# Joined attentions: one quad of scores and one small job a unit on TensorE, then the preceding unit's probabilities

**Profile.** One profiled execution on the slowest core, in us unless ns is written; L12 is line 12 of the kernel. 1 busy time (PEld: TensorE's weight loads), 2 busy tenths in 40 slices (PEclk: granted clock), 3 DMA queues, 4 the chain that ended last, 5 costly groups with the idle time before them and its releaser, 6 DMA issues. The chain is left out here.

```text
span 2286.2 us, 37790 instructions
## 1 busy us (share of the span) xinstructions
PE 1602.2 (70%) x9274; PEld 1056.0 (46%) x9275; DVE 1385.5 (61%) x4509; ACT 804.2 (35%) x1710; POOL 677.8 (30%) x903
## 2 busy tenths in 40 slices
PE   5979997499999447656555555655645356999990
PEld 4855554467776323333333332333333153666660
DVE  2544444444444443988888979798999814444435
ACT  1224443111111013646464656464656421111110
POOL 1321111023223112333435252525262411232221
PEclk9999999599999757767677777786856577999995
DMA  7300000300101250000000000000020051111103
GB/s 269 123 10 10 9 9 1 134 30 32 34 33 32 64 175 1 6 1 6 1 5 0 5 0 5 0 5 0 5 99 13 1 189 37 32 32 34 32 28 113
DMA packets 57858, 92.52 MB, mean 40 GB/s; under 512 B 5968, under 2 KB 47760, under 8 KB 57232
## 3 DMA queue, kind: packets, MB, share of 16 engines
q1 hardware_dynamic: 36592, 57.50, 7.2%
q0 software_dynamic: 7488, 20.46, 2.8%
q10 hardware_dynamic: 13664, 13.38, 1.9%
HBM read 74.81 MB, written 16.52 MB: 40 GB/s over the span
## 5 line engine op out<-in xcount | busy, mean ns | idle before, releaser
L1420 PE MATMUL c_t<-ident,c_prob 128*128 128x128 f32 x512 | 116.0, 367 | 327.6 <-POOL c_prob L1234 321.4
L1234 POOL TENSOR_TENSOR c_prob<-w_up,c_prob 128x512 f32<-128x512 f32 x128 | 162.3, 1268 | 526.9 <-ACT c_prob L1744 526.6
L1874 DVE MATCH_REPLACE8 w_up<-c_top,w_up 128x256 f32<-128x256 f32 x768 | 307.9, 408 | 0.4 <-issue 0.4
L1870 DVE MAX8 c_top<-w_up 128x8 f32<-128x256 f32 x768 | 286.2, 413 | 1.8 <-DVE c_top L1870 1.7
L2295 PE MATMUL e_u<-w_up,e_xgT 128*128 x624 | 285.8, 601 | 1.9 <-DVE e_xgT L2355 1.4
L2345 ACT ACTIVATE e_hid<-e_raw 128x512 f32<-128x512 f32 x156 | 98.3, 630 | 529.8 <-DVE e_raw L2375 529.8
L2316 PE MATMUL e_yb<-w_down,e_hidT 128*128 x1248 | 282.5, 379 | 1.1 <-DVE e_hidT L2363 1.1
L1420 PEld LDWEIGHTS c_t<-ident,c_prob 128*128 128x128 f32 x512 | 74.8, 183 | 394.0 <-POOL c_prob L1234 325.4
L2316 PEld LDWEIGHTS e_yb<-w_down,e_hidT 128*128 128x128 f32 x1248 | 231.2, 190 | 30.7 <-issue 2.5
L2375 DVE TENSOR_TENSOR e_raw<-e_u,r_bias_up 128x512 f32<-128x512 f32 x156 | 107.9, 692 | 147.6 <-PE e_u L2295 147.6
L2295 PEld LDWEIGHTS e_u<-w_up,e_xgT 128*128 128x128 f32 x624 | 114.2, 193 | 118.0 <-issue 118.0
(11 more groups left out here) (312 smaller groups left out, 2854.5 us busy)
## 6 DMA issues: line engine op xcount, KB each, us to landing
w_up<-in_L_up SPq DMA_DIRECT2D x16, 1024.0 KB, 13.3
w_down<-in_L_down SPq DMA_DIRECT2D x16, 1024.0 KB, 12.5
r_bias_up<-in_L_b_up SPq DMA_DIRECT2D x2, 4096.0 KB, 18.6
k_rows<-ys ACTq DMA_DIRECT2D x32, 256.0 KB, 2.8
c_cT<-in_ctxT SPq DMA_DIRECT2D x16, 256.0 KB, 2.7
x_rows<-x_all SPq DMA_DIRECT2D x2, 2048.0 KB, 8.9
x_all<-in_x ACTq DMA_DIRECT2D x1, 2048.0 KB, 13.5
e_bias_down<-in_L_b_down SPq DMA_DIRECT2D x2, 1024.0 KB, 4.5
```

The costliest lines, as they stand in the source:

```text
L1234: nc.gpsimd.tensor_tensor(prob[:, u % 2, :, :], kept[:, u % 2, :, :], prob[:, u % 2, :, :], ALU.subtract).then_inc(c_p_ready, 1)
L1420: last = nc.tensor.transpose(t_bank[:, c:c + P], prob[:, u % 2, h, kt * P:(kt + 1) * P], g.ident[:, :])
L1870: nc.vector.max(top8[:, u % 2, h, r, :], src[h]).then_inc(top_step, 1)
L1874: last = nc.vector.match_replace(rest[:, u % 2, h, :], top8[:, u % 2, h, r, :], src[h], NEG)
```

**Old kernel.**

- time, median of 3 runs: 2289.97 us (2288.04 to 2290.1)
- the profiled execution's own time, and its span: 2288.0 us, 2286.2 us
- VectorE, busy over the span: 1385.5 us (61%)
- TensorE: 1602.2 us (70%)
- ScalarE: 804.2 us (35%)
- GpSimd: 677.8 us (30%)
- maximum of eight (L1870), 1024 instructions: 413 ns each, first at 906.6 us, last at 1818.2 us
- replacement (L1874), 1024 instructions: 408 ns each
- exponential of kept scores (L1736), 256 instructions: 500 ns each

**Task.**

```python
# self attention of layer 1
result = (embeddings @ w_qkv).reshape(b, s, 3, NUM_HEADS, HEAD)
scores = jnp.einsum('bnqd,bnkd->bnqk', q, k) / jnp.sqrt(jnp.float32(h))
ctx = jnp.einsum('bnqk,bnkd->bnqd', jax.nn.softmax(scores, axis=-1), v)
# cross attention of layer 1: only the 32 largest scores of a row count
q = _split_heads(query @ Wq.T + bq, B, Q); k = ...; v = ...
scores = jnp.einsum('bhqd,bhkd->bhqk', q, k) / SCALE
top_scores, top_idx = jax.lax.top_k(scores, 32)
w = jax.nn.softmax(top_scores, axis=-1)
out = jnp.einsum('bhqk,bhqkd->bhqd', w, top_v) @ Wo.T + bo
```

**Patch.** Each list of units is written anew. On TensorE a unit now does at most one quad of scores, then at most one small job, then the gather and the transposition of the preceding unit's probabilities. ScalarE, VectorE and GpSimd follow the same order. `maxT` gets two buffers, one for each half of the heads. The second projection of the cross attention (`c_qk(n, 1)`) moves into the body before, and `c_normalize(i, 0)` into the body after. The arithmetic is unchanged. In the part on TensorE the lines taken out are not shown here; they are those of the kernel before.

```diff
--- before.py
+++ after.py
@@ -1093,7 +1093,7 @@
         pieces = core.sb("s1_pieces", [P, 2 * QT, P], BF16)
-        maxT = core.sb("s1_maxT", [P, 2, S], BF16)
+        maxT = core.sb("s1_maxT", [P, KC, 2, S], BF16)
@@ -1149,7 +1149,7 @@
                 def load(j):
-                    wait_reuse(sp, c_qk_ps, j)
+                    wait_reuse(sp, c_v_ps, j)
@@ -1248,41 +1248,44 @@
                 scale_rows(s_norm, 0)
                 c_take(0)
                 split_maxima(STEP, 0)
+                split_maxima(STEP, 1)
                 pool.wait_ge(bias_ready, 1)
                 def body(i, later, following, third):
+                    n = i + STEP
                     for u in range(UNITS):
                         if u:
                             subtract(i, u - 1)
                         elif later:
                             subtract(i - STEP, UNITS - 1)
-                        if u == 0 and following:
-                            split_maxima(i + STEP, 1)
-                        if u == 1 and third:
-                            s_take(i + 2 * STEP)
-                        if u == 5 and later:
+                        if u == 0 and third:
+                            s_take(n + STEP)
+                        if u == 1 and later:
+                            c_normalize(i - STEP, 0)
+                        if u == 4 and following:
+                            s_normalize(n, 0)
+                        if u == 6 and later:
                             c_normalize(i - STEP, 1)
                         if u == 7 and following:
-                            s_normalize(i + STEP, 0)
-                        if u == 8 and later:
+                            s_normalize(n, 1)
+                        if u == 8 and following:
+                            s_residual(n)
+                        if u == 9 and following:
+                            scale_rows(s_norm, n)
+                        if u == 10 and following:
+                            c_take(n)
+                        if u == 10 and third:
+                            split_maxima(n + STEP, 0)
+                        if u == 11 and later:
                             c_residual(i - STEP)
-                        if u == 9:
-                            if following:
-                                s_normalize(i + STEP, 1)
-                                s_residual(i + STEP)
-                            if later:
-                                scale_rows(c_norm, i - STEP)
-                        if u == 10 and following:
-                            scale_rows(s_norm, i + STEP)
-                        if u == 11 and following:
-                            c_take(i + STEP)
-                        if u == 12:
-                            c_normalize(i, 0)
-                            if third:
-                                split_maxima(i + 2 * STEP, 0)
+                        if u == 12 and later:
+                            scale_rows(c_norm, i - STEP)
+                        if u == 14 and third:
+                            split_maxima(n + STEP, 1)
                 batches(pool, body)
                 subtract(last_base, UNITS - 1)
+                c_normalize(last_base, 0)
                 c_normalize(last_base, 1)
                 c_residual(last_base)
                 scale_rows(c_norm, last_base)
@@ -1365,7 +1368,7 @@
                         rows = slice(32 * j, 32 * j + 32)
-                        nc.tensor.matmul(fold(banks[j][:, :], 2), g.ones16[rows, :], maxT[rows, :, :],
+                        nc.tensor.matmul(fold(banks[j][:, :], 2), g.ones16[rows, :], maxT[rows, m, :, :],
                                          start=False, stop=True).then_inc(s_t_ps, 1)
@@ -1513,115 +1516,141 @@
                 c_turn_x(0)
                 c_qk(0, 0)
                 c_score(0, 0, 0, s_max_ready, STEP + HALF + PAIRS)
+                c_qk(0, 1)
+                pe.wait_ge(c_qk_ready, STEP)
                 turn_maxima(STEP, 0)
+                pe.wait_ge(maxT_ready, STEP + HALF)
                 def body(i, later, following, third):
                     n = i + STEP
                     for u in range(UNITS):
+
+                        if following:
+                            if u == 0:
+                                mirror(n, 0, 0, c_s_read, i)
+                            if u == 1:
+                                mirror(n, 0, 1, s_exp_ready, n)
+                            if u == 2:
+                                c_score(i, 0, 1, s_exp_ready, n + PAIRS)
+                            if u == 3:
+                                mirror(n, 1, 0, c_s_read, i + PAIRS)
+                            if u == 4:
+                                mirror(n, 1, 1, s_exp_ready, n + HALF)
+                            if u == 5:
+                                c_score(i, 1, 0, s_exp_ready, n + HALF + PAIRS)
+                        else:
+                            if u == 2:
+                                c_score(i, 0, 1, c_s_read, i)
+                            if u == 5:
+                                c_score(i, 1, 0, c_s_read, i + PAIRS)
+                        if third:
+                            if u == 6:
+                                s_score(n + STEP, 0, 0, c_s_read, i + HALF)
+                            if u == 8:
+                                s_score(n + STEP, 0, 1, s_max_ready, n + STEP)
+                            if u == 10:
+                                c_score(i, 1, 1, s_max_ready, n + STEP + PAIRS)
+                            if u == 11:
+                                s_score(n + STEP, 1, 0, c_s_read, i + HALF + PAIRS)
+                            if u == 13:
+                                s_score(n + STEP, 1, 1, s_max_ready, n + STEP + HALF)
+                            if u == 15:
+                                c_score(n, 0, 0, s_max_ready, n + STEP + HALF + PAIRS)
+                        else:
+                            if u == 10:
+                                c_score(i, 1, 1, c_s_read, i + HALF)
+                            if u == 15 and following:
+                                c_score(n, 0, 0, c_s_read, i + HALF + PAIRS)
+
+                        if u == 0:
+                            if later:
+                                pe.wait_ge(c_token_ready, i - HALF)
+                            if following:
+                                turn_maxima(n, 1)
+                        if u == 1:
+                            if following:
+                                pe.wait_ge(maxT_ready, n + STEP)
+                            c_v(i)
+                        if u == 2:
+                            pe.wait_ge(c_v_ready, i + STEP)
+                            if third:
+                                s_turn_x(n + STEP)
+                            if following:
+                                s_gather(n, 0)
+                        if u == 3:
+                            if third:
+                                pe.wait_ge(s_xT_ready, n + 2 * STEP)
+                            if following:
+                                s_turn_raw(n, 0)
+                        if u == 4:
+                            if following:
+                                pe.wait_ge(s_token_ready, n + HALF)
+                            if third:
+                                s_qk(n + STEP, 0)
+                        if u == 5:
+                            if third:
+                                pe.wait_ge(s_qk_ready, n + STEP + HALF)
+                            if later:
+                                c_turn_raw(i - STEP, 1)
+                            if following:
+                                s_gather(n, 1)
+                        if u == 6:
+                            if later:
+                                pe.wait_ge(c_token_ready, i)
+                            if following:
+                                s_turn_raw(n, 1)
+                        if u == 7:
+                            if following:
+                                pe.wait_ge(s_token_ready, n + STEP)
+                            if third:
+                                s_v(n + STEP)
+                        if u == 8:
+                            if third:
+                                pe.wait_ge(s_v_ready, n + 2 * STEP)
+                            if later:
+                                turn_context(i - STEP)
+                        if u == 9:
+                            if later:
+                                pe.wait_ge(c_ctxT_ready, i)
+                            if third:
+                                s_qk(n + STEP, 1)
+                        if u == 10:
+                            if third:
+                                pe.wait_ge(s_qk_ready, n + 2 * STEP)
+                            if later:
+                                tail(i - STEP)
+                        if u == 11:
+                            if later:
+                                pe.wait_ge(c_y_ready, i)
```

(151 more changed lines are left out.)

**After the run.** Run time went down by 3.5%.

The changed kernel takes 2209.22 us (median of 4 runs, 2205.88 to 2214.14) against 2290.03 us; the ratio is 0.9647, 95% interval 0.9625 to 0.9669. It is 81 us faster, and the forecast of 2230 us was 21 us too slow, inside its range.

What follows compares the result with a forecast made beforehand. VectorE was taken to set the pace, busy 102.37 of 120 us, with 98.9 us of idle time to win. The terms 40 + 14 + 20 - 14 = 60 us gave 2230 us, range 2202 to 2264.

Steps and rivals of the forecast that it cites:

- VectorE sets the pace and only its idle time, 98.9 us, can be won: Second layer's joined attentions: VectorE is busy 102.37 of 120 us, its selections stay, so only 98.9 us of waits can go.
- The quad of self scores in unit 12 stands behind two jobs and unit 11's probabilities; 40 of 44.7 us come back: VectorE's waits for self-attention scores, up to 7.1 us, one a batch: projecting earlier and quads first win 40 of 44.7 us.
- The residual comes in time: 14 of 17.2 us: VectorE's wait for the residual from GpSimd: its projection now stands ahead of its unit's probabilities, winning 14 of 17.2 us.
- Cross scores are copied earlier: 20 of 37 us: VectorE's waits ahead of a unit's first maximum: cross-score copies move one or two units ahead of their selection, winning 20 us.
- Six quads in a row make ScalarE fall behind by 4 us; 12 us charged: Units 0 to 5: ScalarE needs about 6.4 us a unit against VectorE's 5.8; lag 4 us, mostly buffered, costing 12 us.
- 2 us for the normalization behind the last unit: End of the attention phase: a context normalization that moves behind the last unit was charged as 2 us of new wait.

**Why the prediction was right, and where it was off.**

The main cause, shown: TensorE now does the quad (four score matmuls) and at most one small job of a unit while ScalarE and GpSimd are still making the preceding unit's probabilities, and does not stand for those probabilities first. ScalarE, which works in order, then finds quads and jobs ready, its last exponential of a unit is on time, and VectorE, whose selections set the pace, hardly stops. Between its first and its last selection its idle time fell from 93.6 to 12.3 us, and the kernel from 2290.0 to 2209.2 us.

It takes both halves, the order inside a unit and which job and quad belongs to which unit. With only the transposition of the preceding unit's probabilities moved behind jobs and quads the kernel took 2257.3 us (the kernel before 2296.7 us on that chip). With the new distribution over the units and the transposition first the kernel took 2400.9 us, or 2295.2 us with the score copies a unit later. In both of these the self attention's product of probabilities and values stood behind the transposition, which it did not before, so what the distribution gives with exactly the old order stays open. With both halves the kernel takes 2209.2 us. The new lists of VectorE and GpSimd, and the quad ahead of the job of its unit, are part of the change that no run tried alone. ScalarE's part of the order gives nothing (2207.0 us without it); moving only the small job of the changed kernel, with the self attention's product, behind TensorE's transposition gives 2306.8 us. That ScalarE is now the early one is seen from its last exponential of a unit: it waited for VectorE 64 times and 97.8 us in all before, 116 times and 218.6 us after.

- *VectorE sets the pace and only its idle time, 98.9 us, can be won.* Right. Its busy time is the same (1385.5 and 1384.3 us), the stretch of selections is 80.9 us shorter, and the waits inside it 81.3 us. Of the 98.9 us, 5.3 us lie ahead of the first selection and 10.6 us are idle time at the jumps of VectorE's loop; neither part was won.
- *The quad of self scores in unit 12 stands behind two jobs and unit 11's probabilities; 40 of 44.7 us come back.* Right, 40.7 us, and the 4.0 us that are left lie ahead of the first selection. Each obstacle was taken away alone: with the one projection moved to unit 9 the waits fell to 15.9 us and the kernel took 2259.2 us; with only the order changed, 10.9 us and 2257.3 us (both against 2296.7 us).
- *The residual comes in time: 14 of 17.2 us.* All 17.2 us came back, a term that was too small by 3 us. The new distribution did it: with the order alone 18.5 us remained, with the new distribution, TensorE's transposition first and the copies a unit later 0.9 us.
- *Cross scores are copied earlier: 20 of 37 us.* The size is right, 20.2 us; the reason is only half of it. The wait of about 4 us before unit 8, 20.0 us over five batches, was one for a copy that stood right behind the last exponential of unit 6, and the two jobs of unit 6 held that one back. And copying earlier does harm where the quad is not first: it was most of the loss in the run that took 2400.9 us, and copied a unit later it took 2295.2 us. The prediction named the quad's place as a help and did not see that the earlier copies depend on it.
- *Six quads in a row make ScalarE fall behind by 4 us; 12 us charged.* This is the step that failed, a term that was mis-sized: it cost nothing. VectorE's largest wait in units 1 to 5 after the change is 0.2 us. The forecast added the mean durations of single passes (592 and 503 ns) to 6.4 us a unit, which is right only for a unit with two small passes, and passes that follow each other overlap. In the trace four passes over a quad take 2.04 us, not 2.37, and two take 0.91 us, not 1.01. A unit with one small pass (unit 3 of one batch, from 1145.27 us) takes 4.04 us from the quad's first pass to the turned probabilities and 0.91 us for its last exponential, 4.95 us; unit 2, with two small passes, takes 4.52 + 0.91 = 5.43 us. Both are below VectorE's 5.8 us a unit (5.76 us from the first maximum of unit 4 to that of unit 5). In units 1 to 3 ScalarE even waits 0.4 to 1.1 us for VectorE; only in unit 4, whose job is three passes, does it lag, by about 0.6 us, and it has caught up in the next. The Trainium skill ("ScalarE: Activation LUTs", What ACT_TABLE_LOAD costs) has ScalarE's back-to-back activations overlap by about 93 ns; this trace agrees, with (2.37 - 2.04) / 3 = 0.11 us and 1.01 - 0.91 = 0.10 us.
- *2 us for the normalization behind the last unit.* A second term that came to nothing: the wait at the end of the phase is 20.8 us before and after.

Without those 14 us and with the residual in full the sum would have been 77 us, against 81 measured. The granted clock of TensorE, 0.73 before and 0.77 after over 960 to 1560 us, is not what gave the gain: with ScalarE's order undone it was 0.74 and the kernel took 2207.0 us.

**What to carry to other kernels.**

When in-order engines pass work round in a ring (here VectorE to ScalarE to GpSimd to TensorE to ScalarE), put on each engine first what does not depend on the ring's youngest link, and that link's consumer last; before moving a reader of a result to the same step as its producer, look whether the producer stands ahead of the ring's wait. Placement and order are not to be judged apart: here the order alone gave 39 us, the placement with the transposition first lost 104 us (5 us with the score copies a unit later), and both together gave 81 us. Yet moving one job out of a crowded unit gave 37 us with no change of order. When you ask whether an engine can keep a pace, take the merged duration of a run of passes from the timeline, not the mean of one times their number.

**What the runs showed of the hardware.**

VectorE stands about 2.6 us at each jump back of its loop over the batches. Before as after there are four such waits (10.6 us before, 10.4 us after), put down to "issue"; after the change they lie 108.3 to 108.5 us apart, with everything that the next selection reads ready. One of them, and the next:

```profile
1126.76 0.75 DVE L1898 MAX8 c_top<-w_down 128x8 f32<-128x256 f32 x2 [2.59 <-issue]
1235.27 0.75 DVE L1898 MAX8 c_top<-w_down 128x8 f32<-128x256 f32 x2 [2.72 <-issue]
```

The loop runs five times and so jumps back four times; behind its last pass there is no such wait. Every other kernel run here stands 2.5 to 2.9 us at the same four places. The Trainium skill ("Runtime: NRT & Kernel Launch", Instruction fetch mechanics) says that a taken branch to a target that is no longer among the instructions held near the engine has to fetch it first; the four waits agree with that, but no run here tried a shorter or an unrolled loop. ScalarE, with 180 instructions recorded in the 120 us from 1140 us against VectorE's 457, shows no gap there.

The granted clock of TensorE, a mean over its levels of 1.2 and 2.4 GHz, rose in the steady stretch from 0.73 to 0.79, with TensorE busy 73.27 us of 120 us and not 69.34 us. The level shows in single jobs: the self attention's product took 1.93 us at a granted clock of 1.00 after the change, and 3.64 us at 0.50 in the kernel that took 2400.9 us. There the clock over 960 to 1560 us was 0.68. No run changed the clock alone.
